# A decoder layer's self-attention: context first, ordered loads, a split first normalisation, a warm-up, and the 129th key of each tile moved to VectorE

**Profiler page.** The page is one execution under the profiler, slowest core; times in us unless marked ns, Lnnn a source line. Parts: engine busy times, 40 slices in busy tenths (PEclk is TensorE's granted clock), DMA queues, the critical chain, the costliest instruction groups (busy, mean ns, idle before and its releaser), DMA issues. The chain is left out here.

```text
span 948.5 us, 17927 instructions
## 1 busy us (share of the span) xinstructions
PE 838.0 (88%) x7058; PEld 369.9 (39%) x7058; DVE 722.0 (76%) x1368; ACT 652.2 (69%) x1170; POOL 200.3 (21%) x263
## 2 busy tenths in 40 slices
PE   5698988999889789999999999999999999757665
PEld 2355565556556323323222322232232222235453
DVE  2645754554443889999999999999999994759973
ACT  1122441331223399999999999999999999946786
POOL 2420223000000000032233213330101000550664
PEclk9899999999999799999999999999999999969998
DMA  8000000000000100000000000000000000000002
GB/s 286 22 23 1 1 2 1 0 1 1 1 0 1 72 19 2 2 2 1 2 2 2 2 2 2 2 2 2 2 2 2 2 2 1 2 0 1 1 12 78
DMA packets 8561, 13.29 MB, mean 14 GB/s; under 512 B 989, under 2 KB 6814, under 8 KB 8222
## 3 DMA queue, kind: packets, MB, share of 16 engines
q1 hardware_dynamic: 8334, 11.36, 3.5%
q10 hardware_dynamic: 144, 0.79, 0.3%
HBM read 9.92 MB, written 2.10 MB: 13 GB/s over the span
## 5 line engine op out<-in xcount | busy, mean ns | idle before, releaser
L1311 ACT ACTIVATE xprobs<-xs_ps 128x512 f32<-128x512 f32 x805 | 428.3, 596 | 25.5 <-PE xs_ps L1452 12.2
L1339 DVE TENSOR_REDUCE part_max<-m_ps 128x1 f32<-128x512 f32 x704 | 426.8, 680 | 12.9 <-PE m_ps L1428 10.9
L1463 PE MATMUL xo_ps<-xprobs,values_sb 128*32 128x256 f32 (+1 forms) x3328 | 269.1, 394 | 15.4 <-ACT outT L1287 6.8
L1452 PE MATMUL xs_ps<-q_feats,key_feats 52*128 52x512 f16 x805 | 242.1, 385 | 5.4 <-ACT xprobs L1311 3.9
L1428 PE MATMUL m_ps<-key_feats,q_feats 50*128 50x512 f16 x704 | 215.7, 384 | 0.0
L1463 PEld LDWEIGHTS xo_ps<-xprobs,values_sb 128*32 128x32 f32 (+1 forms) x3328 | 67.5, 108 | 153.8 <-ACT xprobs L1311 129.7
L1452 PEld LDWEIGHTS xs_ps<-q_feats,key_feats 52*128 52x128 f16 x805 | 53.3, 94 | 174.6 <-ACT xprobs L1311 140.1
L528 ACT ACTIVATE probsT<-tp 128x512 f32<-128x512 f32 (+3 forms) x43 | 23.4, 544 | 133.0 <-PE tp L928 133.0
L942 PE MATMUL o_ps<-v_sb,probsT 128*128 128x256 f32 x302 | 78.5, 386 | 3.2 <-DVE x_sb L768 3.2
L942 PEld LDWEIGHTS o_ps<-v_sb,probsT 128*128 128x128 f32 x302 | 52.9, 190 | 14.9 <-issue 6.7
L761 DVE TENSOR_REDUCE neg_row<-s_ps 128x1 f32<-128x129 f32 (+15 forms) x16 | 20.6, 1290 | 45.4 <-PE s_ps L920 45.4
(11 more groups left out here) (251 smaller groups left out, 1069.5 us busy)
## 6 DMA issues: line engine op xcount, KB each, us to landing
x_sb<-x_dram SPq DMA_DIRECT2D x4, 512.0 KB, 8.5
out_dram<-x_sb SPq DMA_DIRECT2D x8, 256.0 KB, 2.1
ctx_sb<-ctx_in_dram SPq DMA_DIRECT2D x1, 1536.0 KB
cos_sb<-cos_dram SPq DMA_DIRECT2D x4, 256.0 KB, 5.0
sin_sb<-sin_dram SPq DMA_DIRECT2D x4, 256.0 KB, 5.4
q_feats<-max_rows SPq DMA_DIRECT2D x64, 2.0 KB
w1f<-w_dram SPq DMA_DIRECT2D x1, 1024.0 KB, 5.7
w2f<-w_dram SPq DMA_DIRECT2D x1, 1024.0 KB, 7.8
```

Source lines behind the costliest of these rows:

```text
L1311: nc.scalar.activation(probs[n % 2][0:keys, h, :], score_bank(r, k, h)[0:keys, :], ACT.Exp, scale=1.0 / GAIN).then_inc(exps_done, 1)
L1339: nc.vector.tensor_reduce(parts[:, t, h, c:c + 1], bank[:], AX.X, ALU.max).then_inc(max_read, 1)
L1452: nc.tensor.matmul(score_bank(r, k, h)[0:keys, :], key_feats[half, (r % GROUPS * HG + h) // 2, k * P:k * P + keys], q_feats[r % GROUPS][ha ...
L1463: last = nc.tensor.matmul(o_ps[h * 32:(h + 1) * 32, cols], values_sb[0:keys, k, g * HG + h, :], probs[n % 2][0:keys, h, cols], start=k == ...
```

**Timings so far.**

| what | value |
|---|---|
| median of 3 runs | 952.02 us (951.96 to 953.07) |
| the profiled execution | 950.49 us, span 948.5 us |
| PE busy over the span | 838.0 us (88%) |
| DVE busy | 722.0 us (76%) |
| ACT busy | 652.2 us (69%) |
| POOL busy | 200.3 us (21%) |
| mean granted TensorE clock | 0.972 |

**Reference program.**

```python
x = x + _L0_attn_ref(_layernorm(x, axis=-1), L0_attn_Wq, L0_attn_Wk, L0_attn_Wv)
x = x + _L0_xattn_ref(_layernorm(x, axis=-1), ctx_1024, ctx_1024, mask_BxS2_ik0, ...)
x = x + _L0_ffn_ref(_layernorm(x, axis=-1), L0_ffn_w1, ...)

# _L0_attn_ref: one head of width 256, rotary tables on Q and K
scores = jnp.einsum('bqd,bkd->bqk', Qr, Kr) / jnp.sqrt(jnp.float32(d))
mask = jnp.tril(jnp.ones((T, T), dtype=bool), k=1)      # a query sees one key beyond itself
scores = jnp.where(mask[None, :, :], scores, -jnp.inf)
out = jnp.einsum('bqk,bkd->bqd', jax.nn.softmax(scores, axis=-1), V)

# _L0_xattn_ref: 16 heads of width 16 over 1601 context tokens
k = _heads(x_k @ Wk.T + bk)
v = _heads(x_v @ Wv.T + bv)
```

**Change tried.**

- The extra key is no longer a block. VectorE multiplies its probability with the inverse of the row total (`weights`) and adds that multiple of the value row to the last 32 rows of the tile (`residual`); ScalarE issues the DMA that brings the value row to the last partition (`last_row_value`). The transposed probabilities have three buffers instead of four, and there are 40 groups instead of 43.
- The plan is rewritten: the context's first transposes and keys come before the first normalised rows, and the tasks are spread over the smaller number of groups.
- The first normalisation is done in two halves. The loads have a new order, all on SyncE; the context and the cross-attention's weights come in two pieces.
- TensorE does 24 transposes of the identity ahead of its first task. GpSimd's clearing is cut up and placed in the plan.

The waits on renamed semaphores are cut below.

```diff
--- before.py
+++ after.py
@@ -180,8 +180,11 @@
 TAIL = S2 - WIDE * BANK
 NMAX = HG * (QT * WIDE + 1)
 LEAD = 16
+LAST_ROWS = slice(P - 32, P)
 PER = TILES // QB
 CTX_GROUPS = [(a, min(a + 4, KT)) for a in range(0, KT, 4)]
+LN_PARTS = [range(0, 2), range(2, 4)] + [range(c * PER, (c + 1) * PER) for c in range(1, QB)]
+WARM_UP = 24
 QK_ORDER = [1, 0, 3, 2, 5, 4, 7, 6]
 
 
@@ -194,7 +197,7 @@
 
     groups, through = [], []
     for i in range(TILES):
-        tiles = (width(i) + P - 1) // P
+        tiles = i + 1
         groups += [(i, range(a, min(a + 4, tiles))) for a in range(0, tiles, 4)]
         through.append(len(groups))
     return groups, through
@@ -246,33 +249,32 @@
 
     def write(self):
         add = self.add
-        add(-2, "ln0 nm0 turn0 turn1 qk1 qk0 v0 v1 ln1 ctx0 ctx1 kv0 kv1 ln2 ln3")
-        add(-1, "nm1 kv2 kv3 turn2 turn3 ctx2 ctx3")
-        add(0, "qk3 qk2 kv4 kv5")
-        add(1, "v2 v3 kv6 kv7 ctx4 ctx5")
-        add(2, "wp0 nm2 kv8 kv9 ctx6 ctx7 kv10 kv11")
-        add(3, "kv12 kp0 turn4 turn5 wq0")
-        add(4, "qk5 pk0")
-        add(5, "qk4 qn0 un0")
-        add(6, "v4 v5 kh0 kh1 kh2 kh3 qm0")
-        add(7, "kf0 kf1 kh4 kh5 qt0 qt1")
-        add(8, "kf2 kf3 kh6 kh7 q0 q1 nm3")
-        add(9, "kf4 kf5 kh8 kh9 qs0 turn6 turn7")
-        add(10, "kf6 kf7 kh10 kh11 qk7")
-        add(11, "kf8 kf9 kh12 qk6")
-        add(12, "kf10 kf11 v6 v7 qz0")
-        add(13, "kf12 feats0 qs1")
-        add(15, "qn1")
-        add(16, "qm1")
-        add(17, "qt2 qt3")
-        add(18, "q2 q3")
+        add(-2, "ln0 ln1 ctx0 ctx1 nm0 nm1 kv0 turn0 turn1 kv1 qk1 zp0 zp1 kv2 qk0 kv3 v0 v1 ln2 ctx2 ctx3 ln3 ln4")
+        add(-1, "nm2 kv4 kv5 turn2 turn3 zk0 zk1")
+        add(0, "qk3 qk2 kv6 kv7 zk2 zk3")
+        add(1, "v2 v3 ctx4 ctx5 kv8 zt0")
+        add(2, "wp0 nm3 kv9 kv10 ctx6 ctx7 kv11")
+        add(3, "kv12 kp0 turn4 turn5 wq0 qk5 pk0 zv0 zv1")
+        add(4, "qk4 qn0 un0")
+        add(5, "v4 v5 kh0 kh1 kh2 kh3 qm0")
+        add(6, "kf0 kf1 kh4 kh5 qt0 qt1")
+        add(7, "kf2 kf3 kh6 kh7 q0 q1 nm4")
+        add(8, "kf4 kf5 kh8 kh9 qs0 turn6 turn7")
+        add(9, "kf6 kf7 kh10 kh11 qk7")
+        add(10, "kf8 kf9 kh12 qk6 kf10 kf11")
+        add(11, "v6 v7 qz0 kf12 feats0 qs1")
+        add(12, "zv2 zv3")
+        add(13, "qn1")
+        add(14, "qm1")
+        add(15, "qt2 qt3")
+        add(16, "q2 q3")
         add(first_group(12) + 1, "qn2")
         add(first_group(12) + 2, "qm2")
         add(first_group(12) + 3, "qt4 qt5")
         add(first_group(13) + 1, "q4 q5")
         add(first_group(13) + 3, "feats1")
         units = [("max", (0, j)) for j in range(NMAX)]
-        for g in range(14, NG):
+        for g in range(first_group(8), NG):
             opening = g == first_group(GROUP[g][0])
             for where in ((self.end,) if opening else (self.mid, self.end)):
                 for n in range(2 if g < first_group(10) else 1):
@@ -314,7 +316,9 @@
         kT = area.place("kT", [P, CH, T])
         v_sb = area.place("v_sb", [P, TILES, D])
         probs = [area.place(f"probs2_{i}", [P, T]) for i in range(2)]
-        probsT = area.place("probsT", [P, 4, BANK])
+        probsT = area.place("probsT", [P, 3, BANK])
+        v_extra = area.place("v_extra", [P, 2, D])
+        extra_weight = area.place("extra_weight", [P, 2])
         normed_at = area.at
         normed = area.place("normed1", [P, PER, D])
         normedT = area.place("normedT1", [P, CH, BANK])
...
@@ -419,21 +425,25 @@
                 for table, src in ((cos_sb, cos), (sin_sb, sin)):
                     sp.dma_start(table[c % 2][:], src[:, c * BANK:(c + 1) * BANK]).then_inc(table_loaded[c], 16)
 
-            def rows_of_x(c):
-                sp.dma_start(x_sb[:, c * PER:(c + 1) * PER, :],
-                             x[c * BANK:(c + 1) * BANK, :].rearrange("(t p) d -> p t d", p=P)).then_inc(x_loaded[c], 16)
+            def rows_of_x(n):
+                a, b = LN_PARTS[n].start, LN_PARTS[n].stop
+                sp.dma_start(x_sb[:, a:b, :], x[a * P:b * P, :].rearrange("(t p) d -> p t d", p=P)).then_inc(x_loaded[n], 16)
 
             rows_of_x(0)
+            rows_of_x(1)
+            sp.dma_start(ctx_sb[:, 0:4, :], ctx_in[0:4 * P, :].rearrange("(t p) d -> p t d", p=P)).then_inc(ctx_first, 16)
+            sp.dma_start(wx_sb[:, :, 1:3, :], wx[:, :, 1:3, :]).then_inc(wkv_loaded, 16)
+            sp.dma_start(wa_sb[:], wa).then_inc(wa_loaded, 16)
+            sp.dma_start(bx_sb[:], bx).then_inc(bx_loaded, 16)
             tables(0)
-            sp.dma_start(wx_sb[:], wx).then_inc(wx_loaded, 16)
-            sp.dma_start(ctx_sb[:, 0:KT - 1, :], ctx_in[0:(KT - 1) * P, :].rearrange("(t p) d -> p t d", p=P)).then_inc(ctx_loaded, 16)
+            rows_of_x(2)
+            sp.dma_start(ctx_sb[:, 4:KT - 1, :], ctx_in[4 * P:(KT - 1) * P, :].rearrange("(t p) d -> p t d", p=P)).then_inc(ctx_loaded, 16)
             sp.dma_start(ctx_sb[0:LAST, KT - 1, :], ctx_in[(KT - 1) * P:S2, :]).then_inc(ctx_loaded, 16)
-            sp.dma_start(bx_sb[:], bx).then_inc(wx_loaded, 16)
+            rows_of_x(3)
+            rows_of_x(4)
+            tables(1)
+            sp.dma_start(wx_sb[:, :, 0, :], wx[:, :, 0, :]).then_inc(wq_loaded, 16)
             sp.dma_start(mask_i[:], mask).then_inc(mask_loaded, 16)
-            rows_of_x(1)
-            tables(1)
-            rows_of_x(2)
-            rows_of_x(3)
             sp.dma_start(cw_sb[:], cw).then_inc(conv_loaded, 16)
             sp.dma_start(cb_sb[:], cb).then_inc(conv_loaded, 16)
             for c in range(2, QB):
@@ -449,12 +459,10 @@
 
         @block.scalar
         def _(act):
-            act.dma_start(wa_sb[:], wa).then_inc(wa_loaded, 16)
-
             def tasks(todo):
                 for kind, n in todo:
                     if kind == "ln":
-                        part = slice(n * PER, (n + 1) * PER)
+                        part = slice(LN_PARTS[n].start, LN_PARTS[n].stop)
                         act.wait_ge(var1, n + 1)
                         nc.scalar.activation(std[:, part], var_eps[:, part], ACT.Sqrt).then_inc(std1, 1)
                     elif kind == "turn":
@@ -517,15 +525,25 @@
                     act.wait_ge(probs_clear, i + 1)
                 if i >= 2:
                     act.wait_ge(tp_full, THROUGH[i - 2])
+                    act.wait_ge(weight_ready, i - 1)
                 nc.scalar.activation(probs[i % 2][:, 0:width(i)], s_ps[:, 0:width(i)], ACT.Exp, bias=bias[:, i:i + 1],
                                      scale=SCALE, accum_out=total[:, i:i + 1]).then_inc(probs_ready, 1)
 
+            def last_row_value(i):
+
+                act.wait_ge(v_copied, (i + 1) // 2 + 1)
+                if i >= 2:
+                    act.wait_ge(extra_used, i - 1)
+                else:
+                    act.wait_ge(extra_clear, 1)
+                act.dma_start(v_extra[P - 1:P, i % 2, :], v_sb[0:1, i + 1, :]).then_inc(extra_loaded[i % 2], 16)
+
             def copy_group(g):
                 act.wait_ge(tp_full, g + 1)
-                if g >= 4:
-                    act.wait_ge(pv_done, g - 3)
+                if g >= 3:
+                    act.wait_ge(pv_done, g - 2)
                 n = len(GROUP[g][1]) * P
-                nc.scalar.activation(probsT[:, g % 4, 0:n], tp[g % 2][:, 0:n], ACT.Copy).then_inc(tp_copied, 1)
+                nc.scalar.activation(probsT[:, g % 3, 0:n], tp[g % 2][:, 0:n], ACT.Copy).then_inc(tp_copied, 1)
 
             act.wait_ge(consts, 9)
             preload(ACT.Sqrt)
@@ -533,6 +551,8 @@
             exps(0)
             tasks(PLAN.end[-1])
             for g, (i, tiles) in enumerate(GROUP):
+                if g == first_group(i) and i + 1 < TILES:
+                    last_row_value(i)
                 copy_group(g)
                 if g == min(first_group(i) + 1, THROUGH[i] - 1) and i + 1 < TILES:
                     exps(i + 1)
...
@@ -571,6 +591,18 @@
                 for kind, n in todo:
                     if kind == "qk":
                         rotate(n)
+                    elif kind == "zp":
+                        pool.wait_ge(normed1, PER)
+                        nc.gpsimd.memset(probs[n][:, near:T], 0.0).then_inc(probs_clear, 1)
+                    elif kind == "zk":
+                        p_steps.then(nc.gpsimd.memset(key_tok[n][:], 0.0))
+                        nc.gpsimd.memset(key_tok[n][:, :, C_ROW:ROWS], C_UNIT).then_inc(tok_clear, 1)
+                    elif kind == "zt":
+                        p_steps.then(nc.gpsimd.memset(q_tok[:], GAIN))
+                    elif kind == "zv":
+                        kts = slice(KT * n // 4, KT * (n + 1) // 4)
+                        nc.gpsimd.memset(values_sb[:, kts, :, W + 1:2 * W], 0.0)
+                        nc.gpsimd.memset(values_sb[:, kts, :, W:W + 1], 1.0)
                     elif kind == "kh":
                         k, b = keys_in(n), n % NFK
                         pool.wait_ge(high_ready, 2 * (n + 1))
@@ -592,13 +624,6 @@
```

(74 more changed lines are left out.)

**Forecast.** TensorE was taken to bound the first stage, self-attention with its key preparation. 13 us from the opening and 9 us from the extra key make 22 us, less 3 us for new waits: 933 us, between 927 and 940 us.

**Outcome.** Change in run time: -0.95%.

The changed kernel takes 942.73 us (median of 4 runs, 941.84 to 944.13) against 951.99 us before: a ratio of 0.9905, 95% interval 0.9887 to 0.9924. It is faster by 9.3 us, half of the forecast gain, and 942.7 us lies above the forecast range of 927 to 940 us.

A forecast was written before the change was run, and what follows sets the result against it.

The forecast's parts named there:

- the opening: Start of the kernel: useful TensorE work from about 8.5 us, no second wait, full rate throughout; about 13 us gained.
- the removed blocks of the extra key: Fifteen self-attention tiles each lose a transpose (0.15 us) and a two-part value matmul (0.45 us) on TensorE: 9 us gained.
- new waits: 3 us taken off: keys, values and rotations crowd into the opening on VectorE and GpSimd; work behind fewer groups sits closer.
- What leaves TensorE should come off the end almost whole: First stage, self-attention with key preparation: TensorE busy 47.14 of 50 us, so work removed there should shorten the kernel almost fully.
- VectorE and ScalarE pay with small operations, both with room: Per tile, VectorE gets two small operations and ScalarE a small load; busy 24.89 and 12.42 of 50 us, both have room.
- The sum of waits and half-rate matmuls: In the opening: 2.4 us from an earlier start, 5.5 us for the second wait, 5 us for half-rate matmuls; about 13 us.
- The forecast's own way to the other side: Each of 15 tiles holds back the next's copies or exponentials by 1.5 us: 22 us lost, about 953 us; slower chance 0.04.

**Why the prediction was wrong: right about the opening, wrong about the side of the queue where the extra key's work lands.**

The forecast was 933 us from three terms: 13 us from the opening, 9 us from the removed blocks of the extra key, less 3 us for new waits. The change took 942.7 us.

**The main cause.** The extra key's half, put into the kernel before without the new opening, made it 8.1 us slower: 960.8 us against 952.7 us, where the forecast had 9 us of gain less some new waits. VectorE's weight and addition for each tile (0.16 and 0.51 us on average, 15 times, some 10 us in all) stand in its queue ahead of the copies of key features and the maxima that free TensorE's PSUM banks. TensorE waits there for what was added, and for what was taken off itself as well: in the first group of tile 5 one wait grew from 1.62 to 3.54 us, by 1.92 us. VectorE took 1.28 us longer from the residual addition to the copy that ends the wait (0.9 us for the extra key's addition, 0.2 us for the weight, 0.2 us for a reciprocal that used to stand ahead of the residual), and TensorE came to the wait 0.64 us earlier, reckoned from the residual addition. With the same operations put behind the copies in most groups, and the row statistics and the reciprocal with them, the kernel took 926.0 us; with the two operations left out, 928.3 us. So in that place the two operations cost 14.4 us, more than they last.

**"What leaves TensorE should come off the end almost whole": the step that failed.** The forecast read it from shares of busy time between 200 and 250 us, 47 of 50 us for TensorE against 25 for VectorE. These shares say that VectorE has room, not that it is early. They also lie behind the place of the largest loss: between the residual additions of tile 4 and tile 8, at 102 to 179 us of the changed kernel, 7.6 of the 18.1 us that the change was ahead went away. At the opening of each tile VectorE does the row maximum, the residual and the statistics before it comes to the copies and maxima, and in the kernel before TensorE already waited there: 1.6 us for the key features in the first group of tile 5, 5.5 us in all on the maxima that the next stage needs. What was added in front of that wait cost its whole length there, and what was removed from TensorE in front of it only made TensorE wait earlier.

**"VectorE and ScalarE pay with small operations, both with room": half right.** ScalarE's loads cost nothing that shows. The new opening alone, with the extra key left on TensorE, took 935.6 us; the change without VectorE's two operations, but with the loads, took 928.3 us, 7.3 us less. With the two operations behind the copies it was 9.6 us less, though a part of that can come from the statistics and the reciprocal, which moved with them. So the 9 us of the removed blocks are of the right size (a further four transposes took 0.44 us, not 0.60, which makes 8.4 us), and most of them were to be had once VectorE's order let them through; no run has them alone.

**"New waits, 3 us" was mis-sized.** TensorE's waits for VectorE between 28 and 326 us rose by 11.5 us (21.5 to 33.0 us), and a lower clock came behind some of them: the granted clock from 95 to 150 us was 0.92, against 1.00 in the kernel before and with the two operations put behind the copies. Behind waits of 2.08 and 3.54 us eight value matmuls took 3.35 and 3.33 us instead of 1.89 us, and the granted clock there was 0.50, the lower of the clock's two levels (1.2 and 2.4 GHz). The Trainium skill, page "TensorE: Matmul & The Clock Gate", section "HAM oscillation — how this bites in real kernels", says that idle stretches of TensorE lower its clock, so that a wait is paid a second time in the matmuls behind it. The trace agrees for these two groups, 1.44 us for one of them, but other waits of 2.1 and 2.8 us were followed by full rate. From tile 4 to tile 8 the change took 10.4 us longer than the kernel with the two operations behind the copies, for the same TensorE work: 5.4 us of it were longer waits for VectorE and 5.0 us slower matmuls.

**The opening was right in kind and too small in size.** It gained 17.1 us alone (935.6 us against 952.7 us) where 13 us were forecast. How far a kernel is ahead of the kernel before can be read at VectorE's residual addition of each tile. With the opening alone it was 14.7 us ahead at the first tile and 17.5 us at the fifth, and from there it stayed within 0.6 us to the last tile. The sum of waits and half-rate matmuls that the forecast named explains most of it. The growth behind the first tile fits that two key tiles and two context transposes were already done that used to lie between the first tiles; no run separates this.

**The forecast's own way to the other side came near the mechanism.** It spoke of a longer chain of weight, load and addition that holds back the next tile's copies or exponentials by 1.5 us a tile, 22 us in all. The exponentials did not wait for the weight, nor VectorE for the load. It was the copies of key features and the maxima, which need nothing from the extra key and only stand behind it on the same queue. The cost was 14.4 us, of which the removed blocks gave back only 7.3 us (935.6 to 928.3 us).

**What to carry to other kernels.**

When work is moved from a full engine to one with room, look at what stands behind the new operations in that engine's queue, and whether the full engine waits for it at that point: the wait's row names it. Put work that nobody waits for soon (an addition whose result is read much later, row statistics) behind the copies that free a buffer. Here the order of a handful of small VectorE operations decided between 942.7 and 926.0 us.

**What the runs showed of the hardware.**

- The added VectorE operation (the extra key's addition, 32 rows) takes 0.48 us as a rule, and 0.87 us in the one case in the change where it ran beside GpSimd's subtraction (102.31 to 103.61 us). The kernel with the extra key alone shows it once more (0.85 us), the kernel with the addition late three times, beside GpSimd's additions and subtractions (0.76, 0.77 and 1.47 us). Beside GpSimd's clearing, or where no more than the last 0.2 us of a GpSimd addition overlapped it, it kept its 0.48 us (at 49.8 and 86.8 us in the change). The residual addition of four times as many rows, which reads one operand from PSUM, took 0.48 us beside the same subtraction. The Trainium skill, page "SBUF — State Buffer", section "Who interferes with whom", says that a VectorE instruction with both inputs in SBUF contends with a GpSimd instruction that reads SBUF, not with one that only writes it; the traces agree with it.
- A wait of 1.62 us in the kernel before left the eight value matmuls behind it at 1.89 us; one of 2.08 us, which ended at 122.7 us in the change, was followed by 3.35 us for the same eight. What exactly decides is not settled by these runs: another wait of 2.1 us, at 141 us, was followed by matmuls at full rate. A wait of 2.77 us for the last rotation stands in the change and in the kernel with the addition late; the eight transposes behind it took 1.01 us in the one and 0.61 us in the other.
- Near the start of the span the granted clock did not show the lower rate. In the kernel before it reads 1.00 from 14 to 18 us, in the middle of eight matmuls that took 6.30 us; from 34 to 38 us, where eight of the same size took 6.21 us, it reads 0.50.
- The part of the lead that the stage had won was not wholly kept in the profiled executions: 10.0 us at the last tile's residual addition were 8.1 us at the end of the first round of the cross-attention, and 8.0 to 9.1 us from there. With the opening alone 16.9 us became 15.6 us. Why that round takes up to 2 us more was not tried.
